# A three-layer compressed interaction network: prologue and output rebuilt in parts, and layer 2's product taken for eight chunks at once in 64-row by 32-column tiles

## The chip, the cores and the metric

The kernel runs on one core of a Trainium2 chip. The metric is the device time of one execution in microseconds (us). The median of three runs before the change is 1976.0 us (1975.23 to 1977.01).

## What is computed

The input x has 2048 samples of 32 fields by 32 embedding dimensions. Three layers follow; in each one a 128-row (in the last a 1-row) weight matrix is applied to all products of a row of h and a row of x. In numpy-like form:

```python
h = x                                             # [B, 32, D]
for i, (W, b) in enumerate(zip(Ws, bs)):          # O = 128, 128, 1
    z = einsum('bhd,bmd,ohm->bod', h, x, W.reshape(O, H, F))
    z = relu(z + b[None, :, None])
    if i < 2: h, direct = z[:, :64], z[:, 64:]
    else:     direct = z
    directs.append(direct)
out = sum(concatenate(directs, axis=1), axis=-1)  # [B, 64 + 64 + 1]
```

## The kernel before

The batch is cut into 128 chunks of 16 samples, each 512 columns (sample by dimension). A chunk c has k = c mod 4, group i = c div 4, s = i mod 4 and g = i div 4. Every engine has its own instruction stream, in which `chunks(step)` calls one `step` for each chunk in order; semaphores tie the streams together. The order inside each step is written by hand.

- **Layer 0** is four fp32 matmuls (L415, two instructions each) on `prod0` = xps times rotated rows of x (VectorE, L689), and one more matmul (L423) on the pair product. ScalarE reads the result from the PSUM bank `z0` with `out0` (L527), and `copy_ha` (L534) and `copy_hb` (L543, L547) put its h half twice into the banks `ha` and `hb`. For `hb` the rows are first spread by three DMAs into the tile `hbs` (`spread_hb`, L226), except for the first two chunks, where ScalarE copies them in four parts.
- **The pair product** is made once for four chunks: `product16` (GpSimd, L338), `round16` (ScalarE, L554), `low16` (GpSimd, L343), and copies into `pairB` (`second16`, L562, L564). Its inputs are eight DMAs, `load_pairs`.
- **Layer 1** is six units, in TensorE's order A, P, C, R, Q, S. A unit's products are made by VectorE (L697, L710), rounded to their high part by ScalarE (L516, L521), and their low part is taken by GpSimd for P, R, Q and S (`low`, L348) and by VectorE for A and C (L715). `unit` (L442) then does three matmuls for each of 16 tiles, 48 in all, into the bank `z1`. `out1` (L571, L572) reads it. For chunk 0, `unit32` (L432) does the same in fp32.
- **Layer 2** is linear in h2, so that its weights come first: `layer2_u` (L453), once for four chunks, behind unit A of a chunk with k = 0, does two fp32 products of 128 rows by 64 columns into the two halves of the bank `uz`. VectorE multiplies by x (L721), and once for 16 chunks `layer2_sum` (L459) adds up over the fields, in four products of 128 rows by 32 columns. `out2` (L576), `reduce2` (L727) and a store follow.
- **Prologue**: the weights are loaded, doubled, rotated, transposed by TensorE (L390, L394, L403) and copied out by ScalarE (L630 to L638). The fp32 weights of layer 1 (`w1T32`) lie in the last of the four buffers of `xlo`, so `load_lo(3, 3)` waits until unit S of chunk 0 has used them.
- **Output**: column 128 (layer 2) is written to DRAM rows, read back into `z2c`, the last 16 chunks' part by four DMAs (L315), copied into `outT` (L650), and one DMA (L319) writes the whole output.

The DMA queue SP issues nearly all transfers, in the order of its own `step`: rows to the scratch `x_chunks`, `load_pairs`, `spread_hb`, `load_x4`, `repeat_rows`, `load_hi`, `load_lo`, and at k = 3 `load_xq` (four DMAs of x for layer 2).

Of the kernel before, what the change touches and what calls it, by code (L numbers as in the profile page):

```python
# [17 lines left out]
def cin_kernel(nc, r_x, W0, b0, W1, b1, W2, b2, out):  # L18

# [33 lines left out]
    with ExitStack() as ctx:  # L53
# [15 lines left out]
        prod16 = sb("prod16", [P, C])  # L69
# [7 lines left out]
        direct = sb("direct", [P, BUFS, C])  # L77
        hbs = sb("hbs", [P, C])
        h2 = sb("h2", [P, 2, C])
# [4 lines left out]
        w0raw = h2[:, :, :].rearrange("p a n -> p (a n)")  # L84
        w1raw = prod0[:, :, :].rearrange("p t n -> p (t n)")
# [7 lines left out]
        w1T32 = xlo[:, BUFS - 1, :, :].rearrange("p t n -> p (t n)").rearrange("p (t o) -> p t o", o=O)  # L93
# [5 lines left out]
        w2s = sb("w2s", [P, 2 * F])  # L99
# [15 lines left out]
        s_w1 = sem("w1_in")  # L115
        s_w = sem("small_weights_in")
# [19 lines left out]
        s_xps = sem("x_in_psum")  # L136
        s_p0 = sem("prod0_ready")
        s_p16 = sem("prod16_ready")
        s_h16 = sem("prod16_high_ready")
        s_l16 = sem("pairA_ready")  # L140
        s_b16 = sem("pairB_ready")
# [59 lines left out]

        @block.sync
        def _(sp):
# [19 lines left out]
            def spread_hb(c, k):  # L223
                sp.wait_ge(s_r0, c + 1)
                for dst, src, rows in ((0, Q, Q), (Q, 0, H), (3 * Q, 0, Q)):
                    sp.dma_start(hbs[dst:dst + rows, :], direct[H + src:H + src + rows, k, :]).then_inc(s_hbs, 16)  # L226
# [8 lines left out]
            def load_xq(i, s):  # L235
                for k in range(BUFS):
                    sp.dma_start(v[Q * k:Q * k + Q, s, :], rows_of(BUFS * i + k, 0, F)).then_inc(s_xq, 16)

            def store_z2(g):
                sp.wait_ge(s_z2s, g + 1)  # L240
                for s in range(SLABS):
                    sp.dma_start(z2rows[bass.ds(LOAD * g + BUFS * s, BUFS), :],
                                 z2s[Q * s:Q * s + BUFS, :]).then_inc(s_z2d, 16)

            def step(g, s, k):
# [22 lines left out]
                if c == 0:  # L268
                    sp.wait_ge(s_used["S"], 1)
                    sp.wait_ge(s_wl, 2)  # L270
                    load_lo(BUFS - 1, BUFS - 1)
# [27 lines left out]
            load_lo(1, 1)  # L299
            load_hi(1, 1)  # L300
# [3 lines left out]
            for c in range(BUFS, 2 * BUFS):  # L304
                copy_rows(c, 0, s_rows)
            sp.wait_ge(s_rows, 16 * BUFS)
# [3 lines left out]
            last = LOAD * (NG - 1)  # L310
            sp.wait_ge(s_z2d, 16 * SLABS * (NG - 1))
            sp.dma_start(z2c[0:last, :], z2rows[0:last, :]).then_inc(s_z2c, 16)
            sp.wait_ge(s_z2s, NG)
            for s in range(SLABS):
                sp.dma_start(z2c[last + BUFS * s:last + BUFS * s + BUFS, :],  # L315
                             z2s[Q * s:Q * s + BUFS, :]).then_inc(s_z2c, 16)

            sp.wait_ge(s_otc, 5)
            sp.dma_start(out.rearrange("(p j) o -> p j o", j=CB), outT[:, :, :]).then_inc(s_out, 16)  # L319
            sp.wait_ge(s_out, 16)  # L320

        @block.gpsimd
        def _(pool):
            nc.gpsimd.memset(w2s[:], 0.0).then_inc(s_cst, 1)
# [5 lines left out]
            for q in range(4):  # L330
                pool.wait_ge(s_cst, q + 2)
                nc.gpsimd.memset(qsel[Q * q:Q * q + Q, q:q + 1], 1.0).then_inc(s_cst, 1)

            def product16(g):
                pool.wait_ge(s_x16, 128 * (g + 1))
                if g >= 1:
                    pool.wait_ge(s_b16, g)
# [469 lines left out]
```

## Time and profile before

| | |
|---|---|
| Median of three runs | 1976.0 us |
| The profiled execution | 1974.96 us |
| its span, first to last instruction | 1973.2 us |
| TensorE busy | 1933.9 us (98%) |
| GpSimd busy | 1851.7 us (94%) |
| VectorE busy | 1857.7 us (94%) |
| ScalarE busy | 1615.2 us (82%) |
| DMA | 381.30 MB, mean 193 GB/s |
| Mean granted clock of TensorE | 0.993 |

The busy times are shares of the span. "PEld" is TensorE's weight load, which overlaps its matmuls (PE). POOL is GpSimd, DVE is VectorE, ACT is ScalarE, SP is the DMA queue. Matmul records overlap, so intervals between starts tell more than lengths.

### The profile page before, as it was taken

How to read it: one execution, taken by the hardware profiler on the slowest of the kernel's cores; microseconds unless marked ns; L12 is line 12 of the kernel's file. 1: busy time of each engine (PE TensorE's matmuls, PEld its weight loads, DVE VectorE, ACT ScalarE, POOL GpSimd, SP SyncE). 2: the span in 40 equal slices, each digit the busy share in tenths (PEclk: the TensorE clock that was granted, in tenths of full speed). 3: DMA queues.
4: the chain of work that ended last, by engine and by line, in shares of the span. 5: the costliest groups of instructions: out<-in, count | busy, mean ns of one | idle time of the engine just before them, and what ended most of it. 6: DMA issues, size and time to landing. Idle time of an engine off the chain costs nothing.

```text
span 1973.2 us, 23773 instructions
## 1 busy us (share of the span) xinstructions
PE 1933.9 (98%) x7512; PEld 1381.4 (70%) x7512; DVE 1857.7 (94%) x1340; ACT 1615.2 (82%) x1811; POOL 1851.7 (94%) x584
## 2 busy tenths in 40 slices
PE   5899999999999999999999999999999999999997
PEld 2577777677777777777767777777776777777775
DVE  6799999999999999999999999999999999999996
ACT  4688888888888888888888888888888888888885
POOL 1799999999999999999999999999999999999996
PEclk8899999999999999999999999999999999999999
DMA  8889888888888898888888988889888988888862
GB/s 191 194 199 204 196 200 188 205 198 199 202 190 197 202 204 196 189 200 198 202 198 193 202 197 201 193 198 204 200 193 199 201 195 198 196 192 205 198 158 56
DMA packets 287869, 381.30 MB, mean 193 GB/s; under 512 B 109504, under 2 KB 109504, under 8 KB 287488
## 3 DMA queue, kind: packets, MB, share of 16 engines
q1 hardware_dynamic: 286832, 378.20, 84.6%
q10 hardware_dynamic: 912, 1.59, 0.3%
q8 instruction: 59, 0.97, 0.2%
q14 instruction: 66, 0.54, 0.1%
HBM read 345.53 MB, written 17.84 MB: 184 GB/s over the span
## 4 chain that ended last, share of the span: by engine, by line
PE 89%; POOL 3%; SPq 3%; DMA 1%; ACT 1%; issue 1%; DVE 1%; ACTq 0%; DVEq 0%; POOLq 0%
PE z L442 65%; PE z L415 21%; POOL prodl L348 3%; PE uz L453 1%; PE z L423 1%; SPq L233 1%; DMA hbs<-direct 1%; ACT prodh L516 0%; SPq L217 0%; SPq L226 0%; PE uz L459 0%; SPq L213 0%; DMA x_chunks<-in_r_x_dram 0%; SPq L221 0%; POOL pairA L343 0%
## 5 line engine op out<-in xcount | busy, mean ns | idle before, releaser
L348 POOL TENSOR_TENSOR prodl<-prod,prodh 128x2048 fp32r<-128x2048 f32 x508 | 1768.2, 3516 | 56.3 <-ACT prodh L516 52.0
L516 ACT CAST prodh<-prod 128x2048 fp32r<-128x2048 f32 x508 | 752.8, 1482 | 128.6 <-DVE prod L697 123.7
L442 PE MATMUL z<-prodh,w1Th 128*128 128x512 f32 x2032 | 798.9, 393 | 9.8 <-ACT direct L572 7.3
L442 PE MATMUL z<-prodl,w1Th 128*128 128x512 f32 x2032 | 793.1, 390 | 0.0
L442 PE MATMUL z<-prodh,w1Tl 128*128 128x512 f32 x2032 | 792.7, 390 | 0.0
L442 PEld LDWEIGHTS z<-prodh,w1Th 128*128 128x128 f32 x2032 | 382.7, 188 | 151.2 <-issue 41.8
L415 PE MATMUL z<-prod,w0T 128*128 128x512 f32 x1024 | 460.1, 592 | 0.7 <-ACT xlo L636 0.7
L442 PEld LDWEIGHTS z<-prodh,w1Tl 128*128 128x128 f32 x2032 | 382.5, 188 | 81.2
L442 PEld LDWEIGHTS z<-prodl,w1Th 128*128 128x128 f32 x2032 | 382.4, 188 | 78.0
L715 DVE TENSOR_TENSOR prodl<-dp,prodh 128x1024 fp32r<-128x1024 f32 x254 | 309.8, 1220 | 65.7 <-ACT prodh L521 65.7
L415 PEld LDWEIGHTS z<-prod,w0T 128*128 128x128 f32 x1024 | 193.6, 189 | 195.8 <-issue 185.0
L689 DVE TENSOR_TENSOR prod<-xps,xlo 128x2048 f32<-128x2048 f32 x128 | 292.0, 2281 | 9.8 <-DMA xlo<-x_chunks 9.8
L697 DVE TENSOR_TENSOR prod<-ha,xhi 128x2048 f32<-128x2048 f32 x128 | 293.0, 2289 | 8.7 <-ACT ha L534 8.7
L697 DVE TENSOR_TENSOR prod<-hb,xhi 128x2048 f32<-128x2048 f32 x128 | 292.1, 2282 | 1.3 <-ACT hb L543 1.1
L521 ACT CAST prodh<-dp 128x1024 fp32r<-128x1024 f32 x254 | 255.6, 1006 | 0.3 <-DVE dp L710 0.3
L527 ACT ACTIVATE direct<-z,biases_and_qsel 128x512 f32<-128x512 f32 x128 | 88.2, 689 | 137.2 <-PE z L423 137.1
L710 DVE TENSOR_TENSOR dp<-hb,xlo 128x1024 f32<-128x1024 f32 x127 | 156.5, 1232 | 4.3
L697 DVE TENSOR_TENSOR prod<-hb,xlo 128x1024 f32<-128x1024 f32 x128 | 155.6, 1215 | 0.0
L697 DVE TENSOR_TENSOR prod<-ha,xlo 128x1024 f32<-128x1024 f32 x128 | 155.5, 1215 | 0.0
L710 DVE TENSOR_TENSOR dp<-ha,xlo 128x1024 f32<-128x1024 f32 x127 | 155.3, 1223 | 0.0
L534 ACT COPY ha<-direct 64x512 f32<-64x512 f32 x256 | 149.6, 584 | 4.7
L543 ACT COPY hb<-hbs 128x512 f32<-128x512 f32 x126 | 74.5, 591 | 46.9 <-DMA hbs<-direct 44.1
(75 smaller groups left out, 784.8 us busy)
## 6 DMA issues: line engine op xcount, KB each, us to landing
xlo<-x_chunks SPq DMA_DIRECT2D x512, 256.0 KB, 7.2
xhi<-x_chunks SPq DMA_DIRECT2D x512, 256.0 KB, 4.5
x<-x_chunks SPq DMA_DIRECT2D x512, 64.0 KB, 2.0
hbs<-direct SPq DMA_DIRECT2D x252, 64.0 KB, 2.4
hbs<-direct SPq DMA_DIRECT2D x126, 128.0 KB, 2.5
x_chunks<-in_r_x_dram SPq DMA_DIRECT2D x132, 64.0 KB, 7.7
xa<-x_chunks SPq DMA_DIRECT2D x128, 64.0 KB, 4.8
xb<-x_chunks SPq DMA_DIRECT2D x128, 64.0 KB, 4.7
```

The lines of the kernel that those rows point to most:

```text
L348: nc.gpsimd.tensor_tensor(prodl[:, tiles(n), :], prod1[:, tiles(n), :], prodh[:, tiles(n), :].bitcast(F32), ALU.subtract).then_inc(s_lo[n], 1)
L415: nc.tensor.matmul(z0[:, :], w0T[:, t, :], prod0[:, t, :], start=(t == 0), stop=False)
L442: mm = nc.tensor.matmul(z1[:, :], w, p, start=first and t == FIRST[n] and m == 0, stop=last and t == FIRST[n] + COUNT[n] - 1 and m == len( ...
L516: nc.scalar.copy(prodh[:, tiles(n), :], prod1[:, tiles(n), :]).then_inc(s_hi[n], 1)
L521: nc.scalar.copy(prodh[:, tiles(n), :], dp[:, :, :]).then_inc(s_dh, 1)
L527: nc.scalar.activation(direct[:, k, :], z0[:, :], RELU, bias=b0s[:, :]).then_inc(s_r0, 1)
L534: last = nc.scalar.copy(h1[0][H * half:H * half + H, :], direct[H:O, k, :])
L543: nc.scalar.copy(h1[1][:, :], hbs[:, :]).then_inc(s_hb, 1)
L689: nc.vector.tensor_tensor(prod0[:, :, :], xps[:, :].unsqueeze(1).broadcast_to([P, T0, C]), xlo[:, k, :, :], ALU.mult).then_inc(s_p0, 1)
L697: nc.vector.tensor_tensor(prod1[:, tiles(n), :], h1[SIDE[n]][:, :].unsqueeze(1).broadcast_to([P, COUNT[n], C]), x_of(n, k), ALU.mult).then ...
L710: nc.vector.tensor_tensor(product, h1[SIDE[n]][:, :].unsqueeze(1).broadcast_to([P, COUNT[n], C]), x_of(n, k), ALU.mult).then_inc(s_dp, 1)
L715: nc.vector.tensor_tensor(prodl[:, tiles(n), :], dp[:, :, :], prodh[:, tiles(n), :].bitcast(F32), ALU.subtract).then_inc(s_lo[n], 1)
```

## The change

1. **Layer 2 in small tiles.** `layer2_u` is called once for eight chunks (behind unit A at c mod 8 = 0), with eight fp32 products of 64 rows by 32 columns. `h2` has four slots instead of two; the upper half of its rows holds the odd chunks. The products of the lower rows go to the bank `uz`, those of the upper rows to `z0` (at the very end to `z1`), once `out0` has read it, and the next layer 0 into `z0` waits until VectorE has read the result. VectorE's two multiplies come in the step c mod 8 = 1, one of them ahead of units R and S. `load_xq` issues eight DMAs at c mod 8 = 4. `layer2_sum`, `out2` and `reduce2` come one chunk later.
2. **Prologue.** `w1T32` moves to `v`, the raw W1 to a buffer of `xhi`, and W1 is loaded after the first copy of x. Chunk 0's layer 0 is made in two halves and runs ahead of W1's transposes; chunk 0's units come in the order A, Q, P, C, S, R. GpSimd's `product16(1)` comes behind P and R of chunk 1. Chunk 2's `hb` is copied by ScalarE, and `load_lo(3, 3)` is issued in the prologue.
3. **Output.** The last chunk's layer 1 goes into `z0`. The transposes of the sums come ahead of the last `layer2_sum`, ScalarE and VectorE share their copies, the output is written by two DMAs, and the last part of column 128 by four small DMAs straight from `z2s`.
4. **Tiles.** `prod16` is `xa`, `direct` has three slots, and ScalarE's `out0` waits for the sum of one chunk later than it did.

```diff
-            def layer2_u(i, g, s):
-                pe.wait_ge(s_h2, BUFS * i + BUFS)
-                if s == 0 and (g >= 1):
-                    pe.wait_ge(s_z2, g)
-                elif s >= 1:
-                    pe.wait_ge(s_v, i)
-                for j in range(2):
-                    mm = nc.tensor.matmul(uz[H * j:H * j + H, :], w2s[:, :], h2[:, j, :], start=True, stop=True)
+            def layer2_u(e):
+                pe.wait_ge(s_h2, 8 * e + 8)
+                if e < NC // 8 - 1:
+                    pe.wait_ge(s_r0, 8 * e + 10)
+                else:
+                    pe.wait_ge(s_z1r, NC - 1)
+                if e % 2:
+                    pe.wait_ge(s_v, 2 * e)
+                elif e:
+                    pe.wait_ge(s_z2, e // 2)
+                for j in range(4):
+                    for half, bank in enumerate((uz, z0 if e < NC // 8 - 1 else z1)):
+                        rows = slice(H * half, H * half + H)
+                        mm = nc.tensor.matmul(bank[Q * j:Q * j + Q, :], w2s[rows, :], h2[rows, j, :],
+                                              start=True, stop=True)
                 mm.then_inc(s_u, 1)
...
             def layer0(c, k, i):
                 if c >= 1:
                     pe.wait_ge(s_r0, c)
+                if c % 8 == 2 and c >= 10:
+                    pe.wait_ge(s_v, 2 * (c // 8) - 1)
...
-                if k == 0 and later:
-                    layer2_u(i - 1, g if s else g - 1, (s - 1) % SLABS)
+                if c % 8 == 0 and c >= 8:
+                    layer2_u(c // 8 - 1)
...
+                    sp.wait_ge(s_r16, i + 1)
                     load_pairs(i + 1)
-                if 1 <= c < NC - 1:
-                    spread_hb(c + 1, (k + 1) % BUFS)
+                if 2 <= c < NC - 1:
+                    spread_hb(c + 1)
...
-                if k == 3:
+                if c % 8 == 4:
+                    if c == 4:
+                        sp.wait_ge(s_used["R"], 1)
+                        sp.wait_ge(s_wl, 2)
                     if g >= 1:
                         sp.wait_ge(s_z2s, g)
-                    load_xq(i, s)
-                if k == 3 and s == 0 and (i >= 1):
+                    load_xq(c // 8)
+                if k == 0 and s == 1 and (g >= 1):
                     store_z2(g - 1)
...
-                if pairs:
+                if pairs and c > 1:
                     product16(i + 1)
...
                 low("P", c)
                 low("R", c)
+                if c == 1:
+                    product16(1)
...
-                    unit32("P", first=True)
-                    unit32("A")
+                    unit32("A", first=True)
+                    unit32("Q")
+                    unit32("P")
                     layer0(1, 1, 0)
-                    unit32("Q")
-                    unit32("R")
                     unit32("C")
-                    unit32("S", last=True)
+                    unit32("S")
+                    unit32("R", last=True)
...
             layer0(0, 0, 0)
-            pe.wait_ge(s_trc, 2 + GROUPS)
+            pe.wait_ge(s_wrot, 3)
+            for g in GORDER:
+                transpose_w1(g)
             chunks(step)
-            layer2_u(NS - 1, NG - 1, SLABS - 1)
-            layer2_sum(NG - 1)
+            layer2_u(NC // 8 - 1)
...
+            layer2_sum(NG - 1)
...
-                if k == 1 and later:
-                    layer2(i - 1, (s - 1) % SLABS)
+                if c % 8 == 1 and c >= 9:
+                    layer2(c // 8 - 1, 0)
...
+        def store_last(engine, s):
+            first = LOAD * (NG - 1) + 8 * (s // 2) + s % 2
+            dst = out.rearrange("(c b) o -> c b o", b=CB)[first:first + 7:2, :, O:O + 1].rearrange("k b a -> k (b a)")
+            engine.dma_start(dst, z2s[Q * s:Q * s + 4, :], allow_slow_non_contiguous=True).then_inc(s_out, 16)
```

## Rows read from the trace of the kernel before

**Rows 1.** Part 1 of the page: busy us (share) and instructions of each engine

```profile
PE 1933.9 (98%) x7512; PEld 1381.4 (70%) x7512; DVE 1857.7 (94%) x1340; ACT 1615.2 (82%) x1811; POOL 1851.7 (94%) x584
```

**Rows 2.** The chain that ended last, 95 to 175: start, length, work

```profile
106.58 3.43 PE z L415 x8
...
122.37 3.43 PE z L415 x8
...
136.92 3.43 PE z L415 x8
```

**Rows 3.** Groups by line and shape: busy us, mean ns, idle before

```profile
L348 POOL TENSOR_TENSOR prodl<-prod,prodh 128x2048 fp32r<-128x2048 f32 x254 | 1164.6, 4610 | 41.9 <-ACT prodh L516 38.8
...
L527 ACT ACTIVATE direct<-z,biases_and_qsel 128x512 f32<-128x512 f32 x128 | 88.2, 689 | 137.2 <-PE z L423 137.1
...
L453 PE MATMUL uz<-h,w2s 128*64 128x512 f32 x128 | 34.5, 618 | 0.8 <-ACT h L571 0.8
```

**Rows 4.** Timeline around one sum over the fields, 310 to 318

```profile
312.31 0.39 PE L442 MATMUL z<-prodh,w1Tl 128*128 128x512 f32 x1
312.62 0.16 PEld L459 LDWEIGHTS uz<-v,biases_and_qsel 128*32 128x32 f32 x8 [0.35 <-issue]
312.62 1.07 PE L459 MATMUL uz<-v,biases_and_qsel 128*32 128x512 f32 x8
...
313.62 0.50 PE L442 MATMUL z<-prodh,w1Th 128*128 128x512 f32 x1
```

**Rows 5.** GpSimd's timeline over one group of four chunks, 640 to 703

```profile
642.93 13.91 POOL L348 TENSOR_TENSOR prodl<-prod,prodh 128x2048 fp32r<-128x2048 f32 x4 [0.65 <-ACT prodh L516]
656.77 1.33 POOL L338 TENSOR_TENSOR prod<-xa,xb 128x512 f32<-128x512 f32 x1
...
669.91 2.41 POOL L348 TENSOR_TENSOR prodl<-prod,prodh 128x1024 fp32r<-128x1024 f32 x1 [0.34 <-ACT prodh L516]
672.40 1.29 POOL L343 TENSOR_TENSOR pairA<-prod,pairA 64x512 fp32r<-64x512 f32 x1
673.77 13.94 POOL L348 TENSOR_TENSOR prodl<-prod,prodh 128x2048 fp32r<-128x2048 f32 x4
...
702.46 4.58 POOL L348 TENSOR_TENSOR prodl<-prod,prodh 128x2048 fp32r<-128x2048 f32 x1 [0.67 <-ACT prodh L516]
```

**Rows 6.** All engines, 687.0 to 688, where unit S of chunk 42 begins

```profile
687.85 0.41 PE L442 MATMUL z<-prodh,w1Th 128*128 128x512 f32 x1
```

**Rows 7.** Timeline of the prologue, all engines, 5 to 30 and 40 to 100

```profile
9.55 1.99 ACT L628 COPY prod<-prod 128x1024 f32<-128x1024 f32 x2 [0.56 <-DMA prod<-in_L_rec_W_dram]
...
19.36 1.27 POOL L338 TENSOR_TENSOR prod<-xa,xb 128x512 f32<-128x512 f32 x1 [17.14 <-DMA xb<-x_chunks]
...
24.97 0.50 PE L423 MATMUL z<-pairA,w16c 128*128 128x512 f32 x1 [1.73 <-POOL pairA L343]
...
48.68 1.91 ACT L516 CAST prodh<-prod 128x2048 fp32r<-128x2048 f32 x1
...
52.83 1.28 POOL L338 TENSOR_TENSOR prod<-xa,xb 128x512 f32<-128x512 f32 x1 [27.91 <-DMA xb<-x_chunks]
...
66.31 2.29 DVE L689 TENSOR_TENSOR prod<-xps,xlo 128x2048 f32<-128x2048 f32 x1 [8.32 <-DMA xlo<-x_chunks]
...
74.44 22.93 POOL L348 TENSOR_TENSOR prodl<-prod,prodh 128x2048 fp32r<-128x2048 f32 x6 [5.19 <-ACT prodh L516]
```

**Rows 8.** Waits: who for whom, us in total, times, longest

```profile
ACT hb L543 <- DMA hbs<-direct: 44.1, 30, 11.0
```

**Rows 9.** Busy time by stretch, with granted clock, DMA share and GB/s

```profile
62.80:76.50 13.70, 10.97 (x41) 7.44 (x39) 9.63 (x6) 4.62 (x4) 8.43 (x5) 0.99 1.08 241
76.50:83.30 6.80, 4.83 (x11) 3.80 (x12) 6.74 (x6) 6.65 (x10) 6.80 (x2) 0.51 0.89 192
```

**Rows 10.** The chain that ended last, 1958 to 1974

```profile
1964.33 0.70 DVE z2s L727
...
1967.01 1.58 DMA z2c<-z2s
```

More of the change, by code:

```diff
@@ L299, in _ @@
             load_lo(1, 1)
+            sp.wait_ge(s_wrot, 3)
             load_hi(1, 1)
@@ L409, in layer0 @@
                     pe.wait_ge(s_r0, c)
+                if c % 8 == 2 and c >= 10:
+                    pe.wait_ge(s_v, 2 * (c // 8) - 1)
+                if c == 0:
+                    pe.wait_ge(s_trc, 1)
+                    pe.wait_ge(s_p0h, 1)
+                else:
+                    pe.wait_ge(s_p0, c + 1)
+                for t in range(T0):
+                    if c == 0 and t == 2:
+                        pe.wait_ge(s_p0, 1)
+                    nc.tensor.matmul(z0[:, :], w0T[:, t, :], prod0[:, t, :], start=(t == 0), stop=False)
                 if c == 0:
@@ L412, in layer0 @@
                     pe.wait_ge(s_wl, 1)
-                pe.wait_ge(s_p0, c + 1)
-                for t in range(T0):
-                    nc.tensor.matmul(z0[:, :], w0T[:, t, :], prod0[:, t, :], start=(t == 0), stop=False)
                 if k < 2:
@@ L484, in step @@
                 unit("R", c)
-                if k == 1 and s == 0 and later:
+                if k == 2 and s == 0 and later:
                     layer2_sum(g - 1)
@@ L532, in copy_ha @@
                     act.wait_ge(s_p1["Q"], c)
+                if c == 1:
+                    act.wait_ge(s_p1["P"], 1)
                 for half in range(2):
-                    last = nc.scalar.copy(h1[0][H * half:H * half + H, :], direct[H:O, k, :])
+                    last = nc.scalar.copy(h1[0][H * half:H * half + H, :], direct[H:O, c % 3, :])
                 last.then_inc(s_ha, 1)
@@ L546, in copy_hb @@
                         row = H + Q * ((q + 1) % 2)
-                        last = nc.scalar.copy(h1[1][Q * q:Q * q + Q, :], direct[row:row + Q, c, :])
+                        last = nc.scalar.copy(h1[1][Q * q:Q * q + Q, :], direct[row:row + Q, c % 3, :])
                     last.then_inc(s_hb, 1)
@@ L589, in step @@
                     return
-                cast("P", c)
-                cast_dp("A", c)
-                cast("R", c)
-                if k == 2 and s == 0 and (i >= 1):
-                    out2(g - 1)
-                out1(c - 1, (k - 1) % BUFS, i + (k - 1) // BUFS)
+                if c == 1:
+                    cast_dp("A", 1)
+                    cast("P", 1)
+                    act.wait_ge(s_w, 16 * 4)
+                    out1(0)
+                    cast("R", 1)
+                else:
+                    cast("P", c)
+                    cast_dp("A", c)
+                    cast("R", c)
+                    if k == 3 and s == 0 and (i >= 1):
+                        out2(g - 1)
+                    out1(c - 1)
                 if c + 1 < NC:
@@ L673, in _ @@
             last.then_inc(s_wrot, 1)
+            dve.wait_ge(s_xlo[0], 64)
+            dve.wait_ge(s_xps, 1)
+            for half, done in enumerate((s_p0h, s_p0)):
+                pair = slice(2 * half, 2 * half + 2)
+                nc.vector.tensor_tensor(prod0[:, pair, :], xps[:, :].unsqueeze(1).broadcast_to([P, 2, C]),
+                                        xlo[:, 0, pair, :], ALU.mult).then_inc(done, 1)
+            dve.wait_ge(s_trc, 2)
+            nc.vector.tensor_tensor(w16c[Q:2 * Q, :, :], bank_tiles("w16")[Q:2 * Q],
+                                    w16c[Q:2 * Q, :, :].bitcast(F32), ALU.subtract).then_inc(s_wl, 1)
             dve.wait_ge(s_w1, 16)
-            for r in range(2):
-                nc.vector.tensor_copy(doubled(1)[:, :, F * r:F * r + F], w1v(0)).then_inc(s_prep, 1)
-            dve.wait_ge(s_prep, 6)
-            dve.wait_ge(s_w1d, 2)
+            for n, r in ((1, 0), (1, 1), (2, 0)):
+                nc.vector.tensor_copy(doubled(n)[:, :, F * r:F * r + F], w1v(n - 1)).then_inc(s_prep, 1)
+            dve.wait_ge(s_prep, 7)
+            dve.wait_ge(s_w1d, 1)
             for ab in range(2):
```

276 lines of the change are left out of this document (159 added, 117 removed).

## Prediction

> **What bounds the kernel now.** I read the page's busy times first: TensorE is busy for 98% of the span, GpSimd and VectorE for 94% each [rows 1]. Such shares can hide a second bound, so the chain of waits comes next. From 95 us on it is TensorE almost alone, in a fixed beat: layer 0's matmuls start at 122.37 and again at 136.92, 14.55 us apart; with a `layer2_u` in between it is 15.79 us (106.58 to 122.37) [rows 2]. One `layer2_u` thus costs TensorE 1.24 us, and since 128 of its instructions, four in each, are in the groups [rows 3], there are 32: one for each group of four chunks, of which 31 lie in the loop and the last behind it.
>
> The third view is GpSimd's timeline for one group of four chunks [rows 5]. Four `low` of one chunk take 13.91 us; the pair product adds 1.33 and 1.29. From 642.93 to 702.46, that is 59.53 us, it idles for 0.65 or 0.67 ahead of the chunk with k = 0 and for 0.34 ahead of a unit S with k = 1; the rest is unbroken. Without these its work is 59.53 - 0.67 - 0.34 = 58.5 us for four chunks. TensorE's need without a `layer2_u` would be 4 x 14.55 = 58.2 us. So GpSimd is a second bound, just behind the first. The narrow window shows it: GpSimd ends unit S of chunk 42 (k = 2) at 673.77 + 13.94 = 687.71, and TensorE starts it at 687.85 [rows 5, 6]. There the slack is 0.14 us, nothing to speak of.
>
> The fourth view is the start. The beat begins only at about 95 us, for chunk 4; had it run from the end of chunk 0's layer 0, at 24.97 [rows 7], it would be there 24.97 + 4 x 14.55 = 83.2. The last view is the end of the chain: a series of small steps behind the last matmul [rows 10].
>
> **The change, part by part. Layer 2 in tiles of 64 rows by 32 columns.** It removes 16 of the 31 calls in the loop (c = 4, 12, 20 to 124) and changes 15 (c = 8, 16 to 120). What do eight small fp32 products cost? The trace has no tile of 64 rows. It has four products of 128 rows by 32 columns (`layer2_sum`), that is eight instructions. They hold 1.07 us in all, and between the layer-1 matmuls before and behind them lie 1.31 us where a usual step is 0.23: the insertion costs 1.08 us, up to 0.15 more for the first slower matmuls behind it [rows 4]. Two products of 64 columns cost about as much, 1.24. So column tiles run side by side. If the two row halves do so too, the eight cost 1.24 to 1.35 us; I take 1.28. If nothing overlaps, each of the 16 instructions takes 3.43 / 8 = 0.43 us [rows 2], 6.9 in all; if only the opposite row half waits, neighbours in the order alternate halves, and about five fp32 products of 0.86 lie behind each other, 4.3. I choose 1.28, as four column tiles already take four streams from all 128 partitions at once, the same as eight tiles of 64 rows; the other ends stay for the range.
>
> What speaks against it: the eight weight loads of `layer2_sum` end 0.16 us after they begin, while their matmuls run for 1.07 [rows 4], so loads for the same rows aren't held up by running matmuls. The Trainium skill (TensorE: Matmul & The Clock Gate, section Part 3, Packing small matmuls) says that a weight load overlaps running matmuls only when its row group differs. By that rule the second pass's loads would each wait and the call would come near the serial figure; by the row it stays at 1.28. The trace does not agree with the rule for this shape, so I go by the row.
>
> **What the removed calls give.** Not 16 x 1.24 = 19.8 us. In a group that has lost its call, c mod 8 = 4 to 7, TensorE comes to unit S with k = 2 1.24 us earlier, where the slack is 0.14. GpSimd can recover only idle time that depends on TensorE: the 0.34 ahead of S with k = 1, since the cast there stands behind `out0`, which waits for layer 0. The 0.65 ahead of k = 0 is bound to a layer 0 that lies ahead of the removed call and doesn't move. So TensorE stalls there for 1.24 - 0.14 - 0.34 = 0.76 us, and the group gives 0.48; where the idle 0.34 is missing (it varies), 0.14. I take 0.45 for 14 such groups: 6.3 us. Group 124 to 127 has no pair product to make, GpSimd is 2.6 us ahead, and it gives its full 1.24. Bounds: 14 x 0.14 = 2.0, and 14 x 1.24 = 17.4 if GpSimd's start moves after all. The 15 changed calls add 15 x 0.04 = 0.6. The sum over the fields is moved by a chunk and costs the same.
>
> **New waits in the loop.** The call waits until `out0` of the next chunk has read `z0`. In the chunk with k = 0, `out0` starts when layer 0 is done, 0.8 us after unit A may start, and takes 0.69 [rows 3]; unit A takes 6 x 0.227 = 1.36 us. It fits by about 0.3 us, cost zero; behind the waiting call stand all of unit P and the rest of the chunk, so with the cover gone it would be 15 times the excess. Layer 0 into `z0` waits for one VectorE multiply, which comes behind products of the next chunk that are made some 2.5 us ahead of it: hidden, and units R and S of that one chunk come 0.6 us later on VectorE, while GpSimd is still at P for 4.6 us [rows 3]. `load_pairs` waits for the second copy from `prod16`, which ScalarE makes in the previous step. On the queue, four `load_xq` leave k = 3, where `load_pairs` and `spread_hb` stood behind them; eight come at c mod 8 = 4, where the queue otherwise waits. They are issued in 4 us and delay `spread_hb` by at most 2 to 3, ahead of a copy that is needed 4 us later. ScalarE's other 29 waits for `hbs` are 33.1 us in all, about one in each group of four [rows 8]; nearly all of it is hidden, since the beat holds. I take 1.0 us back for what isn't.
>
> **Prologue.** Three stalls show [rows 7]. (a) The first layer 0 ends at 24.97 because the pair product waits for its DMAs until 19.36, and its rounding then stands behind the cast of all of W1. Now W1's 1 MB, which lands at 9.55, leaves the first 10 us, x comes earlier, and the rounding goes ahead. I take 3 us (bounds 1 and 5). (b) GpSimd starts chunk 1 only behind the second pair product, whose DMAs are late, at 52.83; it ends at 54.11. Now P and R go first, ready at the end of their cast, 48.68 + 1.91 = 50.6. With (a) this is 6.5 us earlier, less 1.3 for the product that now lies between. (c) Chunk 2 starts on GpSimd at 74.44, after 5.19 us of idleness, for ScalarE waited 11.0 us for the DMAs of `hbs` [rows 8] and VectorE 8.32 for `xlo`. Both causes are removed (four copies by ScalarE, 1.8 us more than one; the load issued earlier). That gives 5. Together 5.2 + 5 = 10, as GpSimd is the bound from chunk 1 on and hands on all of it. What could eat it: DMA moves 241 GB/s at a full share in 62.80 to 76.50 [rows 9], and the same bytes are wanted earlier. TensorE's granted clock was 0.51 in 76.50 to 83.30, its 1.2 GHz level [rows 9], after gaps in chunk 1's work; at either level the kernel pays up to 3 us, to be seen in either program. I take 10, bounds 4 and 15.
>
> **Output.** Behind the last matmul the chain has `out1`, `layer2_u`, multiply, sum, `out2`, `reduce2` (ends 1965.03), four DMAs, landing at 1967.01 + 1.58 = 1968.59 [rows 10], a copy, and the output's DMA until 1973.2. The new order adds a second multiply (0.6) and up to 0.5 of transposes ahead of the sum, so `reduce2` ends at about 1966.1. Then two DMAs per queue (1.3) and about 2 to 2.5 of landing, 1970.0; with 0.7 from landing to the span's end, 1970.7. The big DMA starts at about 1964.5 and is done before. Gain 2.5 (1 to 3.5). The last chunk's own bank gains nothing, since GpSimd ends unit S at the same time.
>
> **Sum,** against the profiled 1974.96: -6.3 -1.2 -1.0 +0.6 -10 -2.5 = -20.4, so 1954.6. The median is 1.0 above the profiled run: 1955.5.
>
> **Rivals.** (R1) The row halves exclude each other. A call costs 4.3, that is 15 x 3.0 = 46 us more, 2001. It decides the sign from 1.28 + 20.4 / 15 = 2.6 us a call. For it: no 64-row tile in the trace; against it: the column tiles. Chance 0.08. The half-way case, two waves at about 2.1, gives +12, 1968: 0.07; part of it is covered by GpSimd's slack. (R2) GpSimd takes all: the groups give 0.14 each and the prologue, held by DMA, 4: 1955.5 + 4.3 + 6 = 1966. For it: 94% busy and the 1.07 DMA share. Chance 0.15. (R3) GpSimd's work moves with TensorE and every call removed pays in full, the prologue gives 15: 1955.5 - 11 - 5 = 1939. Against it: the idle 0.65 hangs on an earlier layer 0. Chance 0.06. (R4) A new wait, for `z0` or behind the eight `load_xq`, of 1.5 us in each of 15 places: 1978; chance 0.04.
>
> My forecast with its own range of 1948 to 1963 has 0.60. The 8-in-10 range takes in R2 and goes to 1946 and 1968. What a measurement of this kernel can tell from no change is about 0.2%, 4 us. Faster: 0.60 + 0.15 + 0.06 + 0.06 of the half-way case, 0.87; same 0.03; slower 0.08 + part of R4, 0.10.
>
> **What the next profile would show.** 16 x 16 = 256 instructions of `layer2_u`; from one layer 0 to the next about 15.83 us with a call, 14.55 without. If GpSimd is the bound as I say, idle time of TensorE before matmuls in chunks c mod 8 = 6, released by GpSimd, of about 0.7 us. The beat should begin some 8 to 12 us earlier. Wrong would be shown by calls over 1.5 us, by a wait for ScalarE's `direct` ahead of the call, by a first beat still near 95, or by no stall at c mod 8 = 6.

## The result

The median of four runs after the change is 1955.74 us (1955.53 to 1957.78). The kernel before, measured beside it, took 1976.33 us (1975.23 to 1977.01, four runs). The ratio is 0.9899, with a 95% interval of 0.9886 to 0.9912: about 20 us less. I had predicted 1955.5. The profiled execution is the slowest of the four, 1957.78 us with a span of 1955.0; the spans of the other three are 1953.6 to 1954.1. The ledgers below compare it with the profiled execution before, whose span is 1973.2, and so account for 18.2 us.

The page of the changed kernel: busy times, the granted clock in 40 slices, and the shares of the chain that ended last.

```profile
PE 1917.3 (98%) x7640; PEld 1372.1 (70%) x7640; DVE 1858.5 (95%) x1340; ACT 1622.4 (83%) x1815; POOL 1850.0 (95%) x583
...
PEclk9999999999999999999999999999999999999999
...
PE 55%; POOL 34%; DVE 4%; ACT 3%; issue 2%; DMA 1%; SPq 0%; POOLq 0%; ACTq 0%; DVEq 0%
```

The last of these lines as it was before:

```profile
PE 89%; POOL 3%; SPq 3%; DMA 1%; ACT 1%; issue 1%; DVE 1%; ACTq 0%; DVEq 0%; POOLq 0%
```

Beside [rows 1], TensorE has 16.6 us less to do, ScalarE 7.2 us more, and GpSimd and VectorE what they had. The chain holds the news: GpSimd is now a third of it, where it was 3%. TensorE's shortened work has met the second bound.

**The new call** is seen in TensorE's timeline around chunk 8.

```profile
160.86 0.39 PE L472 MATMUL z<-prodh,w1Tl 128*128 128x512 f32 x1
161.18 0.61 PE L489 MATMUL uz<-h,w2s 64*32 64x512 f32 x1
161.18 0.61 PE L489 MATMUL z<-h,w2s 64*32 64x512 f32 x1
...
161.22 0.61 PE L489 MATMUL z<-h,w2s 64*32 64x512 f32 x1
161.63 0.59 PE L489 MATMUL uz<-h,w2s 64*32 64x512 f32 x1
...
162.20 0.50 PE L472 MATMUL z<-prodh,w1Th 128*128 128x512 f32 x1
```

All eight first passes start between 161.18 and 161.22, the second ones from 161.63 on. From the last layer-1 matmul ahead to the first one behind it are 1.34 us, where an ordinary step is 0.23. In layer 0's starts the call costs 1.26 us (15.81 us with one, 14.55 without; medians over the loop).

The Trainium skill (TensorE: Matmul & The Clock Gate, section Part 3, Packing small matmuls) says that the matmuls of a pack start some 4 ns apart. Here the first and the eighth start 0.04 us apart, some 6 ns for each: the trace agrees in kind, with a step slightly larger.

**The beat** of four chunks without a call, by the starts of layer 0 and the one stall that shows ahead of the last unit of the group's third chunk (the profile's idle time in brackets):

```profile
574.16 3.59 PE L435 MATMUL z<-prod,w0T 128*128 128x512 f32 x8
...
588.71 3.59 PE L435 MATMUL z<-prod,w0T 128*128 128x512 f32 x8
...
603.43 3.59 PE L435 MATMUL z<-prod,w0T 128*128 128x512 f32 x8
...
617.29 0.50 PE L472 MATMUL z<-prodh,w1Th 128*128 128x512 f32 x1 [0.32 <-POOL prodl L362]
617.63 0.39 PE L472 MATMUL z<-prodl,w1Th 128*128 128x512 f32 x1
...
618.79 3.59 PE L435 MATMUL z<-prod,w0T 128*128 128x512 f32 x8
```

The intervals are 14.55, 14.72, 15.36 and, up to the next start at 633.34, 14.55. So TensorE loses 0.17 + 0.81 us in such a group. Layer 0 runs one chunk ahead: the beat that begins with layer 0 of chunk c holds the units of chunk c - 1, so the third one, c mod 8 = 7, holds those of c mod 8 = 6, with the stall ahead of their unit S. Beats are named by the chunk of the layer 0 that begins them from here on. GpSimd's timeline over a like group, to be held against [rows 5]:

```profile
452.95 13.92 POOL L362 TENSOR_TENSOR prodl<-prod,prodh 128x2048 fp32r<-128x2048 f32 x4 [0.68 <-ACT prodh L558]
466.81 1.31 POOL L352 TENSOR_TENSOR xa<-xa,xb 128x512 f32<-128x512 f32 x1
468.07 13.91 POOL L362 TENSOR_TENSOR prodl<-prod,prodh 128x2048 fp32r<-128x2048 f32 x4
482.07 1.29 POOL L357 TENSOR_TENSOR pairA<-xa,pairA 64x512 fp32r<-64x512 f32 x1
483.44 23.03 POOL L362 TENSOR_TENSOR prodl<-prod,prodh 128x2048 fp32r<-128x2048 f32 x6
```

The idle 0.34 us of [rows 5] is gone, the one ahead of k = 0 stands. From there GpSimd doesn't pause for 53.5 us, until the last chunk of the group, and TensorE waits for it. The waits, whose columns are total us, times and the longest, say the same. The first kind holds one wait of 26.3 us in the prologue; the other 79 are 39.2 us, where before there were 93 waits of 52.0. The second kind stood at 7.7 us in 21 waits before.

```profile
POOL prodl L362 <- ACT prodh L558: 65.5, 80, 26.3
PEld z L472 <- POOL prodl L362: 28.8, 61, 2.0
ACT hb L589 <- DMA hbs<-direct: 11.7, 19, 1.6
```

**The prologue**, GpSimd alone, then all engines around the first layer 0:

```profile
50.27 9.17 POOL L362 TENSOR_TENSOR prodl<-prod,prodh 128x2048 fp32r<-128x2048 f32 x2 [26.29 <-ACT prodh L558]
...
66.83 23.04 POOL L362 TENSOR_TENSOR prodl<-prod,prodh 128x2048 fp32r<-128x2048 f32 x6
90.04 4.79 POOL L362 TENSOR_TENSOR prodl<-prod,prodh 128x1024 fp32r<-128x1024 f32 x2 [0.17 <-ACT prodh L558]
```

```profile
18.33 2.35 DVE L740 TENSOR_TENSOR prod<-xps,xlo 128x1024 f32<-128x1024 f32 x2 [7.35 <-DMA xlo<-x_chunks]
...
19.70 6.26 PE L435 MATMUL z<-prod,w0T 128*128 128x512 f32 x8 [7.01 <-DVE prod L740]
...
20.44 1.26 POOL L352 TENSOR_TENSOR xa<-xa,xb 128x512 f32<-128x512 f32 x1 [18.30 <-DMA xb<-x_chunks]
...
25.40 0.80 PE L446 MATMUL z<-pairA,w16c 128*128 128x512 f32 x1
```

GpSimd begins chunk 1 at 50.27 instead of 54.07 and chunk 2 at 66.83 instead of 74.44 [rows 7]. A third gap went too: before, GpSimd stood still for 2.22 us until 99.59, now for 0.17 until 90.04. It is a consequence of chunk 4's layer 0 and not a cause: the cast that ends it stands on ScalarE behind `out0`, which waited for that layer 0 until 95.73.

But layer 0 of chunk 0 is no earlier than before: its last matmul starts at 25.40 here, at 24.97 there. Its eight instructions on the raw products took longer. This is the row before:

```profile
19.58 3.67 PE L415 MATMUL z<-prod,w0T 128*128 128x512 f32 x8 [0.66 <-ACT xlo L636]
```

Before, they start 0.43 us apart, now the first seven some 0.85. Steps are doubled like this elsewhere where the granted clock is at its 1.2 GHz level (0.43 instead of 0.23 in layer 1), though the profile gives 1.00 up to 25. All twelve kernels below show such steps in their first layer 0, kernel 2 with the prologue of before among them, so that the new order causes them isn't shown.

Where the time went, by the start of layer 0's last matmul in chunks 4 and 127 and by the end of the span:

| | before | after | gain |
|---|---|---|---|
| start of the span to chunk 4 | 94.90 | 85.32 | 9.58 |
| chunk 4 to chunk 127 | 1839.76 | 1832.92 | 6.84 |
| chunk 127 to the end | 38.50 | 36.74 | 1.76 |

The first row is from one execution each. Four executions with the changed kernel's prologue (this one and those of kernels 3, 4 and 5 below) have chunk 4's mark between 84.29 and 86.94, and ten with W1 loaded late (this one and kernels 1, 3 to 5 and 7 to 11) have chunk 0's between 24.14 and 26.70. A difference of less than about 2 us at either mark can't be read from a single trace.

### The profile page after: what moved, and what is told of

Read it like the earlier page. It is cut to its first block, busy times and chain, and to the rows that moved or that the text cites. A ratio compares the mean times of both kernels' runs of the same rounds, so it can differ in the third digit from the quotient of the medians.

```text
span 1955.0 us, 24050 instructions
## 1 busy us (share of the span) xinstructions
PE 1917.3 (98%) x7640; PEld 1372.1 (70%) x7640; DVE 1858.5 (95%) x1340; ACT 1622.4 (83%) x1815; POOL 1850.0 (95%) x583
## 4 chain that ended last, share of the span: by engine, by line
PE 55%; POOL 34%; DVE 4%; ACT 3%; issue 2%; DMA 1%; SPq 0%; POOLq 0%; ACTq 0%; DVEq 0%
PE z L472 37%; POOL prodl L362 32%; PE z L435 15%; DVE prod L769 2%; DVE prod L761 2%; ACT prodh L558 2%; POOL pairA L357 1%; PE z L446 1%; POOL xa L352 1%; ACT prodh L563 1%; PE uz L489 1%; DMA xlo<-x_chunks 0%; DVE prodl L791 0%; PE uz L496 0%; PE z L461 0%
## 5 line engine op out<-in xcount | busy, mean ns | idle before, releaser
L810 DVE TENSOR_REDUCE sums<-direct 128x16 f32<-128x512 f32 x128 | 86.6, 676 | 9.9 <-ACT direct L621 9.9
```

The source lines that it names most:

```text
L810: nc.vector.tensor_reduce(sums[:, bass.ds(c * CB, CB)], direct[:, c % 3, :].rearrange("o (b d) -> o b d", d=D), AX_X, ALU.add).then_inc(s_ ...
```

## The experiments

Twelve kernels ran. Each is given as its median, as its ratio to the kernel before on the same chip with its interval, and by what its trace shows. The ones that start from the changed kernel are compared with its 1955.74.

**1. GpSimd's pair product shortened.** If GpSimd is the bound in the groups without a call, its 2.6 us per group are what TensorE waits for.

```diff
-                nc.gpsimd.tensor_tensor(prod16[:, :], xa[:, :], xb[:, :], ALU.mult)
+                n = slice(0, 64 if g >= 1 else C)
+                nc.gpsimd.tensor_tensor(prod16[:, n], xa[:, n], xb[:, n], ALU.mult)
```

The same slice goes into the subtraction for `pairA`.

> The changed kernel, but from the second group of four chunks on GpSimd computes the pair product and its low part for 64 of 512 columns only (the rest is left out), some 2.2 us less GpSimd work for four chunks. Theory G (GpSimd bounds each group that has lost its layer-2 call): the long beats of the changed kernel, 14.73 and 15.36 us behind chunks c mod 8 = 6 and 7, fall to 14.57, 14 x 0.97 = 13.6 us, and some 2 us more in the prologue: 1940 us. Rival T (TensorE alone, with the stall released by something else, such as late rows or ScalarE): no beat changes, 1955.

Measured: 1941.55 us, 0.9826 (0.9812 to 0.9841). Every beat without a call is now 14.55 us. GpSimd's timeline has its idle time back, in four places of a group (the fourth is 0.64 us until 493.43):

```profile
449.78 13.95 POOL L364 TENSOR_TENSOR prodl<-prod,prodh 128x2048 fp32r<-128x2048 f32 x4 [0.65 <-ACT prodh L560]
463.65 0.36 POOL L353 TENSOR_TENSOR xa<-xa,xb 128x64 f32<-128x64 f32 x1
464.35 13.94 POOL L364 TENSOR_TENSOR prodl<-prod,prodh 128x2048 fp32r<-128x2048 f32 x4 [0.34 <-ACT prodh L560]
478.36 0.32 POOL L359 TENSOR_TENSOR pairA<-xa,pairA 64x64 fp32r<-64x64 f32 x1
478.88 13.92 POOL L364 TENSOR_TENSOR prodl<-prod,prodh 128x2048 fp32r<-128x2048 f32 x4 [0.19 <-ACT prodh L560]
```

The stall is GpSimd's, and it costs 14.2 us in all, 0.95 for each of the 15 groups that have it (chunks 4 to 7, 12 to 15 and so on to 116 to 119).

**2. The same in the kernel before.** The same two edits there tell whether GpSimd was a bound already.

> The same edit in the kernel before. Theory G: GpSimd was just hidden there, so only the small excess over the beat (0.04 us in most groups, up to 0.5 in a few) and about 2 us of the prologue go: 1972 us. If GpSimd had been a bound there too, it would save as much as in the changed kernel, 1962.

Measured: 1973.5 us, 0.999 (0.9981 to 0.9999), 1.7 us less. One and the same relief is worth 1.7 us before and 14.2 after. That is the second bound "just behind the first", in two numbers.

**3. The removed calls put back.** In each chunk c mod 8 = 4 from 12 on, four fp32 products of 128 rows by 32 columns go into `uz`, where the old call stood.

```diff
+                if c % 8 == 4 and c >= 12:
+                    extra_call(c, g)
```

> The changed kernel with four more fp32 products of 128 rows by 32 columns (nothing uses them) behind unit A at c mod 8 = 4, 15 times, where the kernel before had its second call; each holds TensorE for 1.23 us. Theory G: 14 of them fall into time in which TensorE waits for GpSimd anyway and cost 1.23 - 0.97 = 0.26 each, the last one costs all: 4.9 us, 1961. Rival T: each costs all, 18.5 us, 1974.

Measured: 1961.36 us, 0.9928 (0.9913 to 0.9943), 5.6 us more for 15 calls of 1.23 us, so 0.37 for each on average. The beats tell the groups apart: with the call, the four chunks of a group take 0.27 us more than in the changed kernel, 14 times, and the last group, which has no stall, the whole 1.23. So nearly four fifths of each removed call had come back as a stall.

**4. GpSimd relieved without leaving work out.** The subtraction for `pairA` moves to VectorE in the groups without a call.

```diff
+                if c % 8 == 6 and i + 1 < NS:
+                    low16_dve(i + 1)
```

> The changed kernel with every second low part of the pair product (those made in chunks c mod 8 = 5) moved from GpSimd (1.29 us) to VectorE, into the next chunk behind unit A's product (0.68 us). Theory G: the stalls of these groups shrink by 1.3 to 1.4 us, more than they have: 13.6 us, 1942. Rival V (VectorE, 95% busy, becomes the bound, or the later low part is waited for): stalls with VectorE or ScalarE as the releaser, and 1950 or more.

Measured: 1962.39 us, 0.9931 (0.9914 to 0.9947). This missed by 20 us and is slower than the changed kernel: the beat at c mod 8 = 7 is 15.74 us instead of 15.36. The first view is that one line's instructions on VectorE: duration in ns, smallest, median and largest. The second is ScalarE and VectorE in time.

```profile
L804 DVE TENSOR_TENSOR pairA<-xa,pairA x15: 1399/1437/1466, 124.4 to 1799.8; 64x512 fp32r<-64x512 f32 x15
```

```profile
482.79 1.45 DVE L804 TENSOR_TENSOR pairA<-xa,pairA 64x512 fp32r<-64x512 f32 x1
...
486.59 1.90 ACT L558 CAST prodh<-prod 128x2048 fp32r<-128x2048 f32 x1 [2.11 <-DVE prod L769]
```

The operation takes 1.44 us; I had assumed the 0.68 of a 512-column operation whose one input lies in PSUM. It lies ahead of unit R's products, so ScalarE's cast of R waits 2.11 us, `out1` stands behind that cast, and TensorE waits for `out1`. In the waits GpSimd's share falls and ScalarE's takes its place (17.7 us in 72 waits in the changed kernel):

```profile
PEld z L472 <- ACT direct L621: 41.3, 87, 1.5
...
PEld z L472 <- POOL prodl L362: 11.6, 28, 2.0
```

The Trainium skill (GPSIMD Engine Reference, section 1, Specifications) says that GpSimd shares its SBUF interfaces with VectorE and that they contend when a VectorE instruction has two SBUF inputs. The trace agrees. This one has two, and in all 15 places it ends 0.55 us after the GpSimd instruction that was running when it began, whatever that left: as if it had waited for that instruction and then taken 0.55 us. GpSimd's next instruction, the row below, took 5.03 us where such a one takes 4.6:

```profile
483.65 5.03 POOL L362 TENSOR_TENSOR prodl<-prod,prodh 128x2048 fp32r<-128x2048 f32 x1
```

Beside an idle GpSimd, the same kind of subtraction with both inputs in SBUF, on 128 rows and four times the columns, isn't slow. This is in the prologue of the changed kernel:

```profile
39.36 2.28 DVE L831 TENSOR_TENSOR w1Tl<-v,w1Th 128x2048 fp32r<-128x2048 f32 x1
```

**5. One row half instead of two.** Both products of a column tile use rows 0 to 63. Number and shape of the instructions are unchanged; the odd chunks' values are left out.

```diff
-                        rows = slice(H * half, H * half + H)
+                        rows = slice(0, H)
```

> The changed kernel, but all eight small products of a layer-2 call read the lower 64 rows (the odd chunks' values are left out), so that no two of one column group can run side by side. Theory (the row halves ran side by side in the changed kernel): the call grows from 1.26 us by one fp32 product, 0.86, to 2.1 us, the beat behind c mod 8 = 1 from 15.81 to 16.7, 15 x 0.86 = 13 us: 1969. Rival (the row halves had only been interleaved, and the columns were what overlapped): nothing changes, 1956.

Measured: 1968.88 us, 0.9968 (0.9956 to 0.9979).

```profile
160.13 1.08 PE L489 MATMUL uz<-h,w2s 64*32 64x512 f32 x8
...
160.59 0.15 PEld L489 LDWEIGHTS z<-h,w2s 64*32 64x32 f32 x4 [0.28 <-issue]
...
161.01 1.06 PE L489 MATMUL z<-h,w2s 64*32 64x512 f32 x8
...
162.00 0.50 PE L472 MATMUL z<-prodh,w1Th 128*128 128x512 f32 x1
```

Now `uz` and `z` run one after the other, and a call costs 2.09 us, two waves. So the halves do run side by side in the changed kernel, and the half-way rival is what it looks like when they don't: predicted at 1968, measured at 1968.9.

The rule on weight loads that the prediction weighed (a load overlaps running matmuls only when its row group differs; the Trainium skill, TensorE: Matmul & The Clock Gate, Part 3, Packing small matmuls) is not borne out here either: the loads for `z` at 160.59 have the rows of `uz`'s matmuls, which run until 161.21.

**6. W1 loaded early again.** Its DMAs are issued in the prologue where they were before, ahead of the first copy of x.

```diff
+            act.dma_start(w1raw, W1).then_inc(s_w1, 16)
```

> The changed kernel with the 1 MB load of W1 issued right behind W0's, as before the change. My prediction's step (a): W1 out of the first 10 us brings the first layer 0 forward, so that here it is later, and 1 to 3 us are lost: 1957 to 1959. Rival (the load now competes with the first xlo, which lands at 18.3 us against 17.1 before the change): W1 early brings the first layer 0 forward or leaves it where it is, 1953 to 1956.

Measured: 1957.78 us, 0.9913 (0.9898 to 0.9928), inside the range that I expected, but not for my reason: layer 0 of chunk 0 is at 23.21, not later than with W1 late. It lies 0.9 us below the earliest of the ten executions with W1 late (24.14 to 26.70), while kernel 12, also with W1 early, has 24.13; so a gain of W1 early isn't shown either. At chunk 4 nothing is left of it (85.00 against 85.32). Putting W1 later isn't what makes the start faster.

**7 to 9. The prologue's other three parts undone, one at a time.** 7 makes the pair product ahead of chunk 1's units again; 8 spreads chunk 2's `hb` by DMAs again; 9 issues `load_lo(3, 3)` in the loop, at c = 0.

```diff
-                if pairs and c > 1:
+                if pairs:
...
-                if 2 <= c < NC - 1:
+                if 1 <= c < NC - 1:
                     spread_hb(c + 1)
...
-            load_lo(3, 3)
+                if c == 0:
+                    load_lo(3, 3)
```

> The changed kernel with the second pair product ahead of GpSimd's low parts of chunk 1, as before the change. Step (b) of the prediction: GpSimd starts chunk 1 when the pairs have landed, near 53 to 56 instead of 50.3, and as it is the bound from there on, chunk 4's layer 0 is later by 2 to 4 us less the 1.3 us of the product: 1957 to 1959. Rival (the prologue isn't bound there): 1956.

> The changed kernel with chunk 2's hb spread by three DMAs, as before the change. Step (c): the rows land behind the large loads, some 5 to 10 us after their issue, ScalarE and then GpSimd wait, and the beat begins 4 to 7 us later: 1960 to 1963. If the queue behind them was the cause only because xlo of chunk 3 was issued at the same time, they land at once: 1956.

> The changed kernel with the load of chunk 3's xlo at the end of the queue's step 0 again, behind xhi of chunk 2. Step (c): VectorE waits for it, 8.3 us before the change, and layer 0 of chunk 3 is late; but GpSimd holds the unit S of chunk 1 until about 66 us, so at most 1 to 3 us of that wait count, 1957 to 1959. Rival (the early load itself holds up the row copies and pairs behind it, and late is no worse): 1955 or less.

| | median us | ratio | layer 0, chunk 0 | chunk 3 | chunk 4 | half clock |
|---|---|---|---|---|---|---|
| before | | | 24.97 | 72.97 | 94.90 | 25.5-35.7, 59.6-63.0, 76.7-83.5 |
| after | 1955.74 | 0.9899 | 25.40 | 69.94 | 85.32 | none |
| 6, W1 | 1957.78 | 0.9913 | 23.21 | 68.02 | 85.00 | none |
| 7, pair product | 1961.05 | 0.993 (0.9915 to 0.9945) | 25.20 | 74.92 | 89.47 | 58.2-65.0 |
| 8, `hb` | 1960.98 | 0.9929 (0.9914 to 0.9944) | 24.50 | 69.13 | 88.93 | 74.1-77.5 |
| 9, `load_lo` | 1965.0 | 0.9944 (0.9927 to 0.996) | 25.62 | 74.32 | 94.01 | 69.5-72.9, 79.7-83.1 |

The columns for the chunks give the start of layer 0's last matmul, the last one where the profile has the granted clock at its 1.2 GHz level before the tail. In all rows but the first, the first layer 0 also starts with the doubled steps told above. One row of each of the three traces holds the wait that came back:

```profile
53.92 1.27 POOL L352 TENSOR_TENSOR xa<-xa,xb 128x512 f32<-128x512 f32 x1 [29.50 <-DMA xb<-x_chunks]
```

```profile
69.25 22.99 POOL L362 TENSOR_TENSOR prodl<-prod,prodh 128x2048 fp32r<-128x2048 f32 x6 [3.33 <-ACT prodh L558]
```

```profile
DVE prod L762 <- DMA xlo<-x_chunks: 10.2, 1, 10.2
```

At chunk 4 the three parts are worth 4.2, 3.6 and 8.7 us, taken back one at a time. That is 16.5 together, while all of them gave 9.6: they lie one behind the other on different paths to the same chunk, and undoing any one of them restores most of a wait that the others alone can't remove. In medians they cost 5.3, 5.2 and 9.3 us. 8 came out as expected, 7 lies 2 us and 9 some 6 us above what I expected. In 9 VectorE's wait of 10.2 us let GpSimd begin chunk 2 at 73.68 instead of 66.83, and 1.8 us more were lost by chunk 4: TensorE's first 12 matmuls of chunk 2 took 4.11 us, with the half clock in them, instead of 2.83 (in 8, 4.44).

**10. The pair product one chunk later.** All of the group's pair work (GpSimd's product and subtraction, ScalarE's rounding) moves from k = 1 to k = 2, to give GpSimd its slack ahead of unit S of k = 2. No work is left out.

```diff
-                pairs = k == 1 and (i + 1 < NS)
+                pairs = k == 2 and (i + 1 < NS)
...
-                elif k >= 2 and pairs:
-                    second16(i + 1, k - 2)
+                elif k == 3 and pairs:
+                    second16(i + 1, 0)
+                    second16(i + 1, 1)
```

> The changed kernel with the pair product, its rounding and its low part one chunk later (k = 2 instead of 1; both copies of ScalarE at k = 3). GpSimd's work is the same, but the low part comes behind unit S of the chunk with k = 2, where TensorE waited. Theory G with the place of the wait: at S of k = 2 GpSimd is then 1.3 us earlier, at k = 3 about even; the 0.97 us of the long beats shrink to 0.1, 14 times: 1943.5, and perhaps 1 us of the prologue. Rival G' (GpSimd's work counts as a sum, wherever it stands): the wait only moves to k = 3 or 0, 1954 to 1956. Rival P (the pair product now comes late for layer 0 of the next group): a wait of TensorE's L446 for pairA.

Measured: 1961.64 us, 0.9927 (0.9912 to 0.9942). A miss. The stall at c mod 8 = 6 and 7 is gone (14.55 both), but new ones stand elsewhere: beats of 15.29 at c mod 8 = 0, 14.78 and 14.80 at 4 and 5. Per eight chunks that is 1.2 us, against 0.97 before the move. GpSimd has the same 58.5 us of work for TensorE's 58.2, and wherever it stands, TensorE meets it. A part of the extra is a wait that the changed kernel hardly has, behind ScalarE, which now makes both `second16` copies in one step:

```profile
DVE prod L768 <- ACT ha L576: 20.2, 32, 0.9
```

**11. Kernel 10 with the calls put back.**

> The kernel with the pairs one chunk later, and the 15 unused calls of four small products from the earlier experiment. Theory G: with GpSimd out of the way each costs nearly all of its 1.23 us, where it had cost 0.37: 15 x 1.2 = 18 us over the kernel with the pairs later, 1961.5. Rival: they still fall into waits, and cost 5 to 6 us.

Measured: 1973.91 us, 0.9994 (0.9985 to 1.0003), 12.3 us over kernel 10, so 0.82 per call on average. That is neither the 1.2 that a GpSimd out of the way would have given nor the 0.37 of kernel 3, and so neither of the two cases that I had expected.

**12. Kernel 10 with W1 early.**

> The kernel with the pairs one chunk later and W1 loaded early, which brought the first layer 0 forward by 2.2 us without a gain at chunk 4, as GpSimd then waited for ScalarE. If that wait came from rows landing late behind the same loads, this gains nothing over the kernel with the pairs later (within 1 us); if GpSimd's pair product in chunk 1 was the cause, it gains 2 us.

Measured: 1962.17 us, 0.9932 (0.9917 to 0.9946), no gain over kernel 10. Layer 0's last matmul of chunk 0 starts at 24.13 (26.70 in kernel 10), chunk 4's only at 88.74 (86.20), with the clock at its half level from 70.7 to 77.5. From chunk 2 to that mark the two traces part at one point alone: GpSimd begins chunk 2 at 67.43 in both and TensorE at 72.14 and 72.15, but TensorE's first 12 matmuls of it take 2.88 us in kernel 10 and 5.28 here. The same window in both, kernel 10 first; behind the length stand the busy us and instructions of TensorE, its weight loads, VectorE, ScalarE and GpSimd, then the granted clock, the DMA share and GB/s:

```profile
70.70:77.50 6.80, 5.44 (x24) 4.43 (x24) 6.76 (x7) 6.66 (x10) 6.80 (x3) 1.00 1.08 228
```

```profile
70.70:77.50 6.80, 5.35 (x13) 4.19 (x14) 6.77 (x7) 6.66 (x10) 6.80 (x3) 0.50 1.08 224
```

So the half clock cost 2.4 us of the 2.5 between them at chunk 4.

No kernel that does all of the work beat the changed one.

## Why the prediction came out right, and where it did not

**The call's price: right.** Predicted 1.28, measured 1.26; kernel 5 shows that this rests on the two row halves running together.

**What the removed calls give: right mechanism, one term too small.** The stall appeared where it was put, for GpSimd, with the recovered 0.34 and the 0.7 that stays. It was sized at 0.76 us and measures 0.97 (0.17 + 0.80, medians). Measured against kernel 1, which has no stall, unit S of that chunk begins 0.84 us late, and 0.13 more are lost behind it, nearly all in the first step (617.29 to 617.63, 0.34 us where a usual one is 0.23). Two more such slow steps, where TensorE comes to a unit just as GpSimd ends it, lie ahead of S; they add nothing, as S begins 0.05 us behind the end of GpSimd's work whatever TensorE did before. So the term was missing the slow step behind the wait, and of the 0.48 us that I took for slack and recovered idle time 0.41 were there. A group gives 0.38 instead of 0.45, of which 0.13 is small excess that the old groups had. The other 0.25 agree with the 0.27 that a call put back costs in a group of kernel 3. With the last group's 1.20 and 0.3 in the group of chunks 4 to 7 the loop gave 6.8; the prediction's three loop terms and the price of the changed calls make 7.9.

**Prologue: the total right, step (a) wrong.** I took 10 us and it gave 9.6. But of that I had put 3 on an earlier first layer 0, from W1's later load. It did not come: its last matmul starts at 25.40 against 24.97. x did not come earlier without W1 ahead of it: `xlo` was there at 18.33 instead of 17.14, the pair product's rows at 20.44 instead of 19.36. The rounding no longer stands behind W1's cast, so the pair product is ready at 23.98 instead of 24.92, but layer 0's other products now end later than that: they start at 19.70, as before, and run at the doubled step until 25.4. At the usual step the last of them would start at 23.2, so that by this estimate, from the same rows, the doubled steps cost 1.4 us here. (b) was counted as 5.2 with that and measures 3.8, 54.07 to 50.27 on GpSimd. (c) was 5, and chunk 2's start on GpSimd is another 3.8 earlier, 7.61 in all. The remaining 2.0 come from the half clock in chunk 2, which I had left out of the sum. These are three rows of TensorE before, at the first and the 12th matmul of chunk 2 and where its unit S begins, and one after, where that unit S begins:

```profile
78.47 0.79 PE L442 MATMUL z<-prodh,w1Th 128*128 128x512 f32 x1 [4.70 <-ACT direct L572]
...
83.33 0.49 PE L442 MATMUL z<-prodh,w1Tl 128*128 128x512 f32 x1
...
90.50 0.39 PE L442 MATMUL z<-prodh,w1Th 128*128 128x512 f32 x1
```

```profile
80.80 0.50 PE L472 MATMUL z<-prodh,w1Th 128*128 128x512 f32 x1 [0.21 <-POOL prodl L362]
```

Before, GpSimd had that unit's low part ready at 88.27, and TensorE came 2.2 us later; after, TensorE comes as soon as GpSimd is done. The first 12 matmuls, which ran while the granted clock was 0.51 [rows 9], took 5.2 us before and 2.8 after, and that difference covers the whole delay. So three terms of 3, 2.2 and 5 are really 0, 3.8 and 3.8, with a fourth of 2.0, and that the sum is close is partly luck.

**Granted clock.** Before, the profile has TensorE at its half level in three stretches, 20.5 us in all; after, in none until the end, but the first layer 0 has the doubled steps. I left its cost open at up to 3 us. It comes back where TensorE waits in the prologue (kernels 7, 8, 9, 12). Kernel 12 against kernel 10 sets it apart from those waits: 2.4 us for a stretch that covers the same 12 matmuls. That fits the 2.3 us of the kernel before.

**Output: 1.8 us instead of 2.5.** `reduce2` ends 31.8 us behind the start of the last chunk's layer-0 matmul instead of 30.4, so the second multiply and the transposes cost 1.4 where I had 1.1; the rest is the DMAs. This is the end of the chain after the change; the last row is the issue of the four small DMAs' first two:

```profile
1949.34 0.69 DVE z2s L805
```

```profile
1950.05 2.74 SPq L210 DMA_DIRECT2D out_dram<-z2s  x2
```

Two of them take that queue 2.74 us, where I had counted 1.3; ScalarE's two take 1.36.

**The rivals.** R1 was excluded (1.26 us a call). R2 (GpSimd takes all) didn't hold: a group gave 0.38 and not 0.14, and the prologue 9.6 and not 4, though x came late for the first layer 0. R3 didn't come about; kernel 1, with GpSimd out of the way, shows what it would have been worth: 1941.6, against my 1939. R4: no wait for ScalarE's `direct` ahead of the call shows, and with `load_xq` in eights the waits for `hbs` fell from 44.1 [rows 8], 11.0 of them the one of chunk 2, to 11.7 us.

**The median** fell by 20.6 us and the profiled spans by 18.2. The sum of my terms, 20.4, is nearer the first, but its terms are checked against the second, where they are 2.2 too large: 1.1 in the loop, 0.4 in the prologue, 0.7 at the end. The other 2.4 us are the spread between executions: the profiled one was the longest of its four.

**What stays open.** Why kernel 10's groups stall exactly where they do: the 20.2 us of `ha` waits explain a part, and the two halves of that edit weren't tried apart. And the price of the half clock in the two earlier stretches before, from 25.5 and from 59.6, which no run sets apart.

## What to carry to other kernels

Before work is taken off the busiest engine, the slack of the second engine is to be measured at its narrowest place in the period, from the end of its work to the start of the bound engine's use of it; a gain beyond that slack comes back as a stall, plus a restart, and shortening the second engine's work in the kernel before and after (1.7 against 14.2 us here) is the test that shows it. Moving a load within the period of such a pair only moved the stall here (kernel 10): it must be shortened, or go to an engine with slack at that very point, which doesn't then wait for the first one (kernel 4). Gains of a prologue aren't a sum over its parts: each part undone here cost 3.6 to 8.7 us of a total of 9.6.

## What the runs showed of the hardware that I had not expected

- VectorE's subtraction of 64x512 with both inputs in SBUF took 1.44 us beside a busy GpSimd (kernel 4), 0.55 of them behind the end of GpSimd's running instruction in each of 15 cases; GpSimd itself needs 1.29 us for the same. It goes the other way too: in the kernel before, GpSimd's first such subtraction took 2.78 us, beside VectorE's 128x2048 one with both inputs in SBUF, which had begun ahead of it and took 2.29.
- Eight fp32 tiles of 64 rows by 32 columns cost 1.26 us, and 2.09 when all sit in one row half: what counts is how many waves of disjoint tiles there are, not the number of instructions.
- A layer-1 matmul that comes just behind a wait costs 0.11 us more than the wait itself (0.34 us to the next start instead of 0.23), also where the wait is too short to show. The first one behind a layer-2 call has the same step (162.20 to 162.53).
- The granted clock was at its 1.2 GHz level for 3.4, 6.8 or (once, before) 10.2 us at a time in the prologues of the kernel before and of kernels 2, 7, 8, 9 and 12, and in none of the others. The first layer 0 of the changed kernel ran at twice the usual step (0.85 us) where the profile gives 1.00: there the low level shows in the steps alone. In kernel 8 TensorE was busy for 1.71 of the 5 us from 70 to 75, and the level fell at 74.1.
